# Four stacked graph layers on one core: one setup phase, 16-bit digits, packed records, and lists of units from counts

**Profile.** One profiled execution on the slowest core, in us unless ns is written; L12 is line 12 of the kernel. 1 busy time (PEld: TensorE's weight loads), 2 busy tenths in 40 slices (PEclk: granted clock), 3 DMA queues, 4 the chain that ended last, 5 costly groups with the idle time before them and its releaser, 6 DMA issues. The chain is left out here.

```text
span 9803.7 us, 124605 instructions
## 1 busy us (share of the span) xinstructions
PE 5375.3 (55%) x21001; PEld 3842.2 (39%) x21002; DVE 5118.6 (52%) x11698; ACT 3911.2 (40%) x9070; POOL 4842.6 (49%) x4948
## 2 busy tenths in 40 slices
PE   5441355555535555554666666477777642555454
PEld 3331233333323333333444444355555531333333
DVE  7443355555545555565777767633333344555556
ACT  4220344444434444441334333244444422444443
POOL 0456444544454444534666666444444434544443
PEclk9555666666666666677888888777777765666667
DMA  4212333333223333322555555233333313333332
GB/s 133 51 49 51 85 86 89 90 87 89 57 81 88 89 89 87 90 60 89 144 155 155 148 153 149 70 87 83 84 85 84 85 42 91 90 89 88 89 87 70
DMA packets 622002, 899.35 MB, mean 92 GB/s; under 512 B 344153, under 2 KB 398070, under 8 KB 621466
## 3 DMA queue, kind: packets, MB, share of 16 engines
q0 software_dynamic: 245984, 649.30, 24.0%
q1 hardware_dynamic: 375514, 223.52, 9.0%
q10 hardware_dynamic: 416, 25.60, 0.8%
HBM read 863.10 MB, written 61.59 MB: 94 GB/s over the span
## 5 line engine op out<-in xcount | busy, mean ns | idle before, releaser
L2343 POOL DMA_INDIRECT ae_ring<-tab_a,ae_idx x808 | 765.6, 948 | 841.1 <-ACT ae_idx L2379 606.6
L1453 POOL DMA_INDIRECT at_ring<-tab_s,at_idx x808 | 769.4, 952 | 821.2 <-DVE at_rows L1506 431.2
L1453 POOL DMA_INDIRECT at_ring_0a<-tab_s,at_idx_0a x808 | 771.0, 954 | 811.9 <-DVE at_rows_0a L1506 428.4
L1453 POOL DMA_INDIRECT at_ring_0b<-tab_s,at_idx_0b x808 | 771.4, 955 | 807.5 <-DVE at_rows_0b L1506 419.9
L1953 POOL DMA_INDIRECT ad_ring<-tab_qv,ad_idx x808 | 774.0, 958 | 605.4 <-issue 221.1
L1629 PE MATMUL at_po_0a<-at_rows_0a,at_hot_0a 128*128 128x264 f32 x1616 | 643.4, 565 | 220.3 <-DVE at_begin_0a L104 120.8
L1629 PE MATMUL at_po_0b<-at_rows_0b,at_hot_0b 128*128 128x264 f32 x1616 | 640.2, 563 | 224.9 <-DVE at_begin_0b L104 126.7
L2491 PE MATMUL ae_pM<-ae_we,ae_featT 64*128 64x256 f32 x1616 | 523.9, 477 | 430.5 <-DVE ae_pre L2451 334.8
L1629 PE MATMUL at_po<-at_rows,at_hot 128*128 128x260 f32 x1616 | 607.6, 540 | 245.9 <-DVE at_begin L104 141.9
L2158 PE MATMUL ad_pk<-node_a,ad_hr 128*128 x1616 | 528.6, 483 | 244.8 <-DVE ad_prod L2028 111.7
L1500 DVE TENSOR_TENSOR acc<-acc,at_po_0a 128x264 f32 x808 | 329.3, 425 | 498.7 <-DMA recs_s<-rnk_recs_now,rnk_pos_now 257.3
(11 more groups left out here) (507 smaller groups left out, 12896.4 us busy)
## 6 DMA issues: line engine op xcount, KB each, us to landing
at_rr_0a<-relrow_d SPq DMA_DIRECT2D x102, 256.0 KB
at_rr_0b<-relrow_d SPq DMA_DIRECT2D x102, 256.0 KB
ad_rr<-relrow_d SPq DMA_DIRECT2D x102, 256.0 KB
at_rr<-relrow_s SPq DMA_DIRECT2D x102, 256.0 KB
ae_feat<-attr_pad SPq DMA_DIRECT2D x808, 32.0 KB
rnk_lrow<-lorow_f SPq DMA_DIRECT2D x98, 256.0 KB
attr_pad<-in_edge_attr_dram ACTq DMA_DIRECT2D x1, 25000.0 KB, 79.9
at_ring_0a<-tab_s,at_idx_0a POOLq DMA_INDIRECT x808
```

What stands on the lines that cost most here:

```text
L1453: eng.indirect_dma_start(out=ring[:, t.slot * STEP + u, :], out_offset=None, in_=table, in_offset=bass.IndirectOffsetOnAxis(ap=idx[:, t.sl ...
L2343: eng.indirect_dma_start(out=ring[:, k, :], out_offset=None, in_=table, in_offset=bass.IndirectOffsetOnAxis(ap=idx[:, k:k + 1], axis=0))\
```

**Starting point.**

| | us |
|---|---|
| median of the timed runs | 9779.76 |
| the profiled execution, its own time | 9806.17 |
| its span | 9803.7 |
| TensorE busy | 5375.3 (55%) |
| VectorE busy | 5118.6 (52%) |
| GpSimd busy | 4842.6 (49%) |
| ScalarE busy | 3911.2 (40%) |
| DMA, software queue | 24.0% of 16 engines' span |
| scatter of sorted records in the ranking (L576), 294 times | 0.977 each |
| copy of the edge attributes, 25 MB, issued in the counting phase | 79.9 to landing |

**Computes.**

```python
edge_index = jnp.stack([src, dst])
h = jnp.maximum(_layernorm(x, axis=-1), 0.0)
x = x + _L0_gnn_ref(h, edge_index, ...)             # sums by dst
h = jnp.maximum(_layernorm(x, axis=-1), 0.0)
x = x + _L1_gnn_ref(h, ..., src, dst)               # sums by dst
h = jnp.maximum(_layernorm(x, axis=-1), 0.0)
x = x + _L2_gnn_ref(h, edge_index, edge_attr_64, L2_gnn_W, L2_gnn_b, L2_gnn_gamma, L2_gnn_beta)  # sums by dst
h = jnp.maximum(_layernorm(x, axis=-1), 0.0)
x = x + _L3_gnn_ref(h, ..., edge_weight, src, dst)  # edge_row = src: sums by src
# every attention: softmax over the edges of a node (segment_max, exp, segment_sum), then
# segment_sum(alpha * features[other end])
```

**Modification.** The functions `setup` and `records` and the first phase of the sort become one phase: the inputs are loaded into SBUF directly (pads are set there), the planes are turned from them, and GpSimd builds the records. The low digit `lo_e` and its compare are 16 bit, with the 8 tiles innermost. GpSimd makes three memsets of the counting phase, one subtraction is dropped, and an activation is issued ahead of the loop. The part of the records that is stored to `edge_recs` is first copied into one packed tile. `units` for "d" also makes the lists of "s" (from the group starts that the counting gives) and `units` for "s" only gathers. The first and last keys beside each unit come from TensorE by shift matrices, not through DRAM. Operations without effect are added or removed at three places (`pad`).

```diff
-    def setup():
...
-                    for key, ap in (("src", src_in), ("dst", dst_in), ("w", ew_in)):
-                        eng.dma_start(padded[key]...[0:E]..., ap...).then_inc(stored, 16)
...
-    def records():
...
-                        eng.dma_start(raw[k][:, :, :], padded[k].rearrange("(c p) e -> p c e", p=TR))
...
-                lo_e = sb("lo_e", [P, T], F32, c1)
+                lo_e = sb("lo_e", [P, T], BF16, c1)
+                def setup():
...
+                                eng.wait_ge(loaded, 144)            # gpsimd
+                                for f, key in enumerate(("dst", "src", "w")):
+                                    eng.tensor_copy(rec[:, :, :, f], raw[key][:, :, :]).then_inc(built, 1)
...
+                                src = raw["src"][:, :, :]           # vector
+                                eng.tensor_copy(planes[:, 0, :, :], src).then_inc(planed, 1)
+                                eng.tensor_copy(planes[:, 1, :, :], raw["dst"][:, :, :]).then_inc(planed, 1)
+                                st.up(eng.tensor_scalar(lo_i[:, :, :], src, P - 1, None, ALU.bitwise_and))
+                                st.own(eng, eng.tensor_scalar(hi_i[:, :, :], src, 7, None, ALU.logical_shift_right))
...
+                                for key, ap in (("src", src_in), ("dst", dst_in), ("w", ew_in)):     # sync
+                                    eng.dma_start(raw[key][:, 0:UC - 1, :], ap[0:(UC - 1) * TR * P].rearrange("(c p e) -> p c e", p=TR, e=P))\
+                                        .then_inc(loaded, 16)
...
-                                    for oh, digit, width in ((ohl[:, h, :, :], lo_e, P), (ohh[:, ts, :], hi_e, NB)):
-                                        eng.tensor_tensor(
-                                            oh, iota_row[:, 0:width].rearrange("p (o n) -> p o n", o=1)
-                                            .to_broadcast([P, HALF, width]),
-                                            digit[:, ts].rearrange("p (u o) -> p u o", o=1).to_broadcast([P, HALF, width]),
-                                            ALU.is_equal).then_inc(hot, 1)
-                            st.own(eng, eng.memset(goes_on[:, :, :], 1.0))
-                            st.own(eng, eng.memset(goes_on[:, :, 0:1], 0.0))
-                            st.own(eng, eng.memset(pre[:, 0:T:HALF, :], 0.0))
+                                    eng.tensor_tensor(ohl[:, h, :, :], digits[:, :, :],
+                                                      lo_e[:, ts].rearrange("p (o k) -> p o k", o=1).to_broadcast([P, P, HALF]),
+                                                      ALU.is_equal).then_inc(hot, 1)
+                                    eng.tensor_tensor(ohh[:, ts, :], ..., ALU.is_equal).then_inc(hot, 1)
...
-                            sums[...], ohl[:, h, k, :],
+                            sums[...], ohl[:, h, :, k],
...
+                            eng.activation(warm[:, :], eps[:, :], ACT.Copy)      # scalar, ahead of the loop
...
-                        eng.dma_start(edge_recs, rec_e[:, :, :].rearrange("p (b k) f -> p b k f", k=HALF)[:, :, SOON:HALF, :]
-                                      .rearrange("p b k f -> p b (k f)")).then_inc(saved, 16)
+                        eng.wait_ge(packed, 1)
+                        eng.dma_start(edge_recs, recs_rest[:, :, :, :].rearrange("p b k f -> p (b k f)")).then_inc(saved, 16)
...
+                        eng.activation(recs_rest[:, :, :, :], rec_e[:, :, :].rearrange("p (b k) f -> p b k f", k=HALF)
+                                       [:, :, SOON:HALF, :], ACT.Copy).then_inc(packed, 1)      # scalar, first in the ranking
...
-    def units(o, scatter=0):
+    def units(o, tables=False, scatter=0, pad=0):
...
+                    eng.wait_ge(beside, 1)                            # vector, right after keym
+                    own(eng.tensor_copy(window[:, :, 0], pf[:, BEFORE:BEFORE + UC]))
+                    own(eng.tensor_copy(window[:, :, P + 1], pf[:, BEHIND:BEHIND + UC]))
+                    own(eng.memset(window[0:1, 0, 0:1], -5.0))
...
+                    if tables:                                        # vector, after the columns: the lists of "s"
+                        eng.wait_ge(mm, 5)
+                        own(eng.tensor_copy(group_col[:, 0:1], pf[0:NB, COLUMN:COLUMN + 1]))
+                        own(eng.tensor_scalar(group_col[:, 1:2], group_col[:, 0:1], float(1 - P), None, ALU.add))
+                        for a in range(2):
+                            own(eng.tensor_scalar(reached[:, a, :], tio[0:NB, :], float(P), group_col[:, a:a + 1],
+                                                  ALU.mult, ALU.is_ge))
+                        eng.wait_ge(mm, 9)
+                        for a in range(2):
+                            own(eng.tensor_scalar(group_ends[:, a, :]..., pb[:, a, :, 0:HT], -1.0, None, ALU.add))
+                        own(eng.scalar_tensor_tensor(out=cnt[:, :], in0=group_ends[:, 1, :], scalar=1.0, in1=group_ends[:, 0, :], ...))
+                        tile_units("s")
+                        lists_of_units("s")
+                    for _ in range(pad):
+                        eng.engine_nop()
...
-                    eng.wait_ge(chain, marks["tuu"])
+                    if tables:
+                        eng.wait_ge(chain, marks["tuu", o])
...
-                    eng.dma_start(flatkeys[1:UP * P + 1].rearrange("(c p e) -> p c e", p=P, e=P), keym[:, :, :])\
-                        .then_inc(saved, 16)
-                    eng.wait_ge(saved, 128)
-                    eng.dma_start(window[:, :, 1:P + 1],
-                                  flatkeys[1:UP * P + 1].rearrange("(c p e) -> p c e", p=P, e=P)).then_inc(windowed, 16)
...
+                    if tables:
+                        store_lists("s")
...
-    units("d", 72)
+    units("d", True, 72, pad=70)
...
-           columns=b1 if second else None, addend=row(b2) if second else None, scatter=n, pad=12 if second else 0)
+           columns=b1 if second else None, addend=row(b2) if second else None, scatter=n, pad=29 if second else 0)
...
-       vecs=[row(L2g)], scores=(L3as, L3an), gathered=1, stores=[(node_a, tab_s, TABW)], scatter=54, pad=96)
+       vecs=[row(L2g)], scores=(L3as, L3an), gathered=1, stores=[(node_a, tab_s, TABW)], scatter=54, pad=14)
```

More of the change, by code:

```diff
@@ L298, in sort_by_source @@
-                ph.end()
-                ph = Phase()
-                hot, summed, kept, placed = (ph.sem(n) for n in ("cnt_hot", "cnt_summed", "cnt_kept", "cnt_placed"))
-                with ExitStack() as c2:
-                    ohl = sb("cnt_lo", [P, 2, HALF, P], BF16, c2)
+                    ohl = sb("cnt_lo", [P, 2, P, HALF], BF16, c2)
+                    digits = sb("cnt_digits", [P, P, HALF], BF16, c2)
                     totals = sb("cnt_totals", [P, NB, BLOCKS], F32, c2)
-                    through = sb("cnt_through", [P, NB, BLOCKS], F32, c2)
+                    through = sb("cnt_through", [P, NB * BLOCKS + 1], F32, c2)
@@ new lines, in _ @@
+                    for k, d in enumerate((1.0, 1.0 - P, -1.0, P - 1.0)):
+                        eng.tensor_scalar(shift[:, k, :], iota_row[:, :], iota_col[:, :], d, ALU.subtract, ALU.is_equal)\
+                            .then_inc(shifts, 1)
+                    if tables:
+                        eng.wait_ge(iotas, 2)
+                        own(eng.tensor_copy(ucol[:, :], ucol_i[:, :]))
+                        own(eng.tensor_copy(tio[:, :], tio_i[:, :]))
+                        eng.wait_ge(loaded, 32)
+                        own(eng.tensor_copy(endi[:, :, :], ends[:, :, :]))
+                        own(eng.tensor_scalar(endi[:, :, :], endi[:, :, :], 7, None, ALU.logical_shift_right))
+                        own(eng.tensor_copy(ends[:, :, :], endi[:, :, :]))
+                        own(eng.scalar_tensor_tensor(out=cnt[0:1, :], in0=ends[:, 1, :], scalar=1.0, in1=ends[:, 0, :],
+                                                     op0=ALU.add, op1=ALU.subtract))
+                        tile_units("d")
+                        marks["uv"] = st.n
+                        eng.wait_ge(mm, 4)
+                        for a in range(2):
+                            own(eng.tensor_copy(uvb[:, a, :].rearrange("p (h t) -> p h t", h=2), pb[:, a, :, 0:HT]))
+                        lists_of_units("d")
@@ new lines, in _ @@
+                    marks["notfirst"] = st.n
+                    if tables:
[5 more added lines that the diff above has]
+                                                  ALU.mult, ALU.is_ge))
+                        marks["reached"] = st.n
+                        eng.wait_ge(mm, 9)
+                        for a in range(2):
+                            own(eng.tensor_scalar(group_ends[:, a, :].rearrange("p (h t) -> p h t", h=2), pb[:, a, :, 0:HT],
+                                                  -1.0, None, ALU.add))
```

(95 more changed lines are left out.)

337 lines of the change are left out of this document (186 added, 151 removed).

**Estimate beforehand.** No single engine was taken to bound the changed ends, chains of phases whose losses count in full; the five big loops are untouched. Terms 30 + 35 + 8 + 20 + 41 - 14 = 120 off 9779.8 gave 9,660 us, range 9,590 to 9,730.

**Outcome.** New time over old: 0.9903, so faster.

The change made the kernel faster: 9679.83 us median of 8 runs (9649.11 to 9708.07) against 9778.57 us for the kernel before, measured beside it (10 runs, 9753.07 to 9789.15). The ratio is 0.9903, 95% interval 0.9886 to 0.9920, which is 98.7 us off. The profiled execution of the kernel after took 9688.09 us, its span is 9686.3 us, and 117.5 us lie between the two spans.

The account below looks back on a forecast made before the run.

Parts of the forecast that it names:

- setup: Start of the kernel: one load from the inputs brings TensorE's first plane turn at about 12 us; 30 us off.
- counting loop: VectorE's 16-bit compare at 0.6 us leaves TensorE next, about 1.25 us a block; table loads go too; 35 us off.
- its tail: After the counting loop: memsets of 2.1 us and a subtraction leave; 8 us off.
- ranking: VectorE's 28.8 us wait for row loads, mostly put down to the edge_recs store in 80-byte pieces; packed, 20 us off.
- Units by source: At the end: GpSimd's 32.0 us wait for the list goes, with the round trip of the keys; 41 us off.
- Table load: Counting loop: 49 loads of 1.28 us, one in every turn, delay the evacuation and go as well.
- Units by destination: Scatters end the phase about 66 us past the list; the second list makes VectorE's chain about 80; 14 us on.
- The strongest case for a slower kernel: Big loops shift in the instruction stream, losing a hundredth or more of 8.5 ms: about 9,830 us; slower 0.07.

**Why the prediction was right on the sum, and wrong in its terms.**

The forecast was 9,660 us, 120 off, within 9,590 to 9,730; measured were 9679.83, 98.7 off. The forecast was a sum of what single chains lose, each counted in full, and that held. **That the sum came near is in part luck**: the terms that were too high (setup, counting loop, its tail) are 41.0 us over in sum, those that were too low (ranking, both units phases) 31.6 under. **The main cause of the gain is the units phase by source at the end, which fell from 104.3 us to 47.9** (41.5 + 62.8 before, 7.3 + 40.6 after); with its list made in its own phase again the kernel lost 41.4 us there and got 2 to 4 back in the early phase. The second is the packed store of `edge_recs`: with that store back in 80-byte pieces alone, the ranking took 527.8 us against 502 to 505 of kernels on the same chip that pack it. The third is the front, 32.0 us up to the ranking. Point by point:

- **Units by source: 41 forecast, 56.4 measured.** The forecast was GpSimd's wait for the list ahead of its gathers, 32.0 us, and 9 for the keys' way through DRAM. The wait went as forecast (34.2 with the start of the phase). Of the other 22.2 us, 9.3 lie in the gathers, 11.8 in the wait at the end of the phase, and 1.1 between: two terms were missed. The small stores of the list and VectorE's work on it slowed the gathers (the two weren't tried apart): with the list in its own phase, the stretch behind the first gather grows from 40.6 to 49.6 us, and one gather takes GpSimd 1257 ns instead of 984. And the totals in 4-byte pieces held the end of the phase open: with them alone put back, that stretch grew from 40.4 to 51.0 us. The keys' way through DRAM gave nearly nothing, by the two timelines (no run put that way back alone): from the last gathered tile to the last table, 22.4 us before and 21.3 after, since the way back was hidden behind the turns of the columns but for 3.4 us, and the matmuls that replace it make VectorE wait 2.1.
- **Ranking: 20 forecast, 25.6 measured.** The mechanism was right: the row load that VectorE waits for stood behind the store of `edge_recs` in 80-byte pieces in the same queue, and with those pieces back alone VectorE's wait was 26.0 us again. In the kernel before 9492 packets under 512 bytes kept the DMA engines nine tenths busy at some 36 GB/s in the wait of 25.7 us. Nothing later hides that wait, so all of it counts.
- **Counting loop: 35 forecast, 10.4 measured; this is the term that failed most.** The forecast took it that with the compare in 16 bit TensorE, at 1.25 us a block, is all that limits the loop. A block of matmuls does take that, but there are two to a turn of the loop and between turns TensorE stood idle 0.46 us more, 22 us in all, so a turn fell from 153.8 / 48.5 = 3.17 us to 143.4 / 48.5 = 2.96 only. TensorE in the kernel after, 100 to 106 us:

```profile
101.38 2.50 PE L331 MATMUL cnt_sums<-ohh,cnt_lo 128*128 x16 [0.46 <-ACT pre L350]
...
104.38 1.94 PE L331 MATMUL cnt_sums<-ohh,cnt_lo 128*128 x11 [0.50 <-ACT pre L350]
```

  Sixteen matmuls, two blocks, run in one piece of 2.5 us, and then there is a gap. What it waits for isn't shown: the profile names ScalarE's `pre`, which ends at 101.38 us too, but the kernel's wait asks only for the evacuation of the block two back, over at 100.2, and for one-hot tiles that were there at 100.8. The other mistake was to read the old pace from VectorE alone, 1.22 + 0.36 us a block: the table load in each turn held the same pace. With the load back and the 16-bit compare kept, the loop took 155.1 us; with the 32-bit compare back and the load gone 149.7; before, with both, 153.8; with neither 143.4. Two limits of nearly the same length: the 16-bit compare alone gives nothing, the table load gone alone 4.1 us, both 10.4; and the 16-bit compare needs a tile of digits that takes VectorE 2.49 to 4.71 us ahead of the loop. Of the compare itself, 0.6 us was estimated and 0.69 measured. The Trainium skill, "VectorE: DVE Perf Modes", section "What auto-detection actually checks", says that an operation with two tensor sources gets at most the doubled rate with 16-bit operands; the trace agrees: 1222 to 692 ns, where the compare of the ranking with one source, of the same 1024 elements in 16 bit, takes 489.
- **Table load.** It took 1283 ns each in 49 turns. The Trainium skill, "ScalarE: Activation LUTs", section "What ACT_TABLE_LOAD costs", states the same 1283 ns for the load; the trace agrees. One activation of the same function ahead of the loop moved it out.
- **Setup: 30 forecast, 15.4 measured.** One load from the inputs was to bring TensorE's first turn of a plane at 12 us; it came at 18.8. The loads landed at 16.4 us, since the sync queue needed 2.6 to 3.5 us to issue each of the three tail rows of 128 bytes, and then the copies of the planes on VectorE took 2.2 us each, where copies of the same size took 0.96 before: GpSimd was building the records at the same time. Sync queue of the kernel after, 0 to 36 us, and VectorE and GpSimd behind it:

```profile
2.30 0.61 SPq L243 DMA_DIRECT2D raw_src<-in_src_dram  x1
2.95 3.46 SPq L245 DMA_DIRECT2D raw_src<-in_src_dram  x1
6.46 0.27 SPq L243 DMA_DIRECT2D raw_dst<-in_dst_dram  x1
6.77 2.85 SPq L245 DMA_DIRECT2D raw_dst<-in_dst_dram  x1
```

```profile
16.41 2.21 DVE L211 CAST set_planes<-raw_src 112x896 f32<-112x896 int32 x1 [11.77 <-DMA raw_w<-in_edge_weight_dram]
18.55 2.21 DVE L212 CAST set_planes<-raw_dst 112x896 f32<-112x896 int32 x1
20.68 2.19 DVE L213 TENSOR_SCALAR set_lo_i<-raw_src 112x896 int32<-112x896 int32 x1
22.79 0.61 DVE L214 TENSOR_SCALAR set_hi_i<-raw_src 112x896 int32<-112x896 int32 x1
```

```profile
17.99 2.29 POOL L193 CAST rec_rows<-raw_src 112x896 f32<-112x896 int32 x1
20.12 2.26 POOL L193 COPY rec_rows<-raw_w 112x896 f32<-112x896 f32 x1
```

The fourth operation of VectorE starts when GpSimd has ended, and takes 0.61 us again.

- **Tail of the counting, two memsets and a subtraction of VectorE: 8 forecast, 6.2 measured.** The memsets and the subtraction went; VectorE now waits 2.5 us for the last evacuation, which the memsets had hidden.
- **Units by destination: 14 lost by the forecast, 3.4 measured.** The forecast let the second list, at the end of VectorE's chain of 80 us, outlast the scatters of GpSimd that end the phase. VectorE's chain took 76 us, but the scatters stand 1.27 us apart, not 0.98: the mean of one leaves out the 0.30 us of issue behind it. So the shadow reached to 861.8 us in the kernel after, and VectorE had its second list done at 852.5. By the timeline, what it costs is that some scatters take 1.65 to 1.72 us instead of 0.97 while VectorE makes the list.
- **What the loops gave back.** The changed stretches gained 110.6 us in the first pair of profiles and 112.4 on another chip, where the timed gains were 98.7 and 78.2. The rest, 12 and 34 us, was not forecast. The 12 can't be placed: in the profiles of the first chip the loops differ by 4. On the other chip the profiles have the five loops 69 us longer in sum, 40 of it in the last attention, 1547.3 us in the kernel before (one profile) and 1587.3 in the kernel after, at no lower granted clock and, but for 10 us in the gathers, with the same durations of instructions. It isn't the counts of operations without effect: with those of before, that loop took 1589.8. The cause stays open. The strongest case for a slower kernel was that the loops lose a hundredth or more of 8.5 ms by their place in the instruction stream, and that this gives 9,830. The kernel wasn't slower. The loops take 7.8 ms (8.6 with what lies between), a hundredth of 8.5 ms less the gain would have given 9,745, and 9,830 takes two. The 34 to 69 us on the other chip are under a hundredth, and no run changed the loops' place but by those counts, so whether they come from it stays open too.

**What to carry to other kernels.**

Before a faster operation is priced, look for every engine that has the same period: a loop's pace that VectorE explains to a percent or two can be held by a ScalarE table load too; here the parts gave nothing and 4.1 us alone and 10.4 together. Judge the price of a small-piece store from what stands behind it in its queue or at the next barrier, not from its own row: 80-byte and 4-byte pieces cost 25 and 10 us here, and packing them cost one or two short operations. Work in the shadow of a row of scatters cost 2 to 4 us here where it had cost 41; such slack is counted by the distance of their starts, not by their mean duration.

**What the runs showed of the hardware that was not expected.**

- VectorE and GpSimd held each other up. A VectorE copy or integer operation over 112 x 896 elements took 0.96 us or less alone and 2.2 us while GpSimd copied. The cast that makes the digits (128 x 1024) took 4.71 us in five of seven profiles and 2.49 in two, beside the same memsets on GpSimd; where it took 2.49, GpSimd's third memset took 2.78 us, and 2.23 where it took 4.71. What decides isn't shown: in all seven VectorE's cast starts 0.18 us after GpSimd's first memset.
- While VectorE ran two-source operations over 784 elements, the first, third and fifth of seven gathers took GpSimd 1.7 times as long as the others. GpSimd in the kernel before, 8105 to 8170 us:

```profile
8107.46 0.96 POOL L752 DMA_INDIRECT un_rec_s<-recs_s,un_tuu_s  x1 [0.31 <-issue]
...
8108.73 1.64 POOL L752 DMA_INDIRECT un_rec_s<-recs_s,un_tuu_s  x1 [0.30 <-issue]
```

- A load of one row of 128 bytes held the sync queue for 2.6 to 3.5 us (2.2 to 3.7 over all eight profiles that have it), where the larger loads around it took 0.3 to 0.6 to issue.
- The chips differ by nearly as much as the change gives: the kernel before took 86 to 90 us less on the two others, and the kernel after 66 less on one of them, though its last attention took 53 us more there.
